# A macaron block on one core: expert weights turned one expert at a time, keys of 64 rows, the subtraction of maxima between the halves of a slot's scores, and loads begun one per slot

### What does this kernel compute?

```python
def ffn(x):                                    # 8 experts, capacity 512 tokens each
    xf = x.reshape(4096, 128)
    scores = softmax(xf @ gate_w.T)
    vals, idx = top_k(scores.T, 512)           # each expert picks its tokens
    y = layernorm(xf[idx]) * ln_w + ln_b
    h = gelu(y @ fc1s[e].T + b1s[e])           # 128 -> 512
    out = (h @ fc2s[e].T + b2s[e]) * vals      # 512 -> 128
    return xf.at[idx].add(out)

def attn(x):                                   # causal, L = 256
    scores = (Q @ K.T + Q . pek[rel]) / sqrt(8)
    attn = softmax(where(causal, scores, -inf))
    out = attn @ V + attn . pev[rel]
    return out @ Wo.T

x = x + 0.5 * ffn(layernorm(x))
x = x + attn(layernorm(x))
x = x + 0.5 * ffn(layernorm(x))
```

### What was edited?

Each expert's weights are turned just before that expert's rows, and its second half follows its first half at once. POOL gathers four experts ahead instead of five. The parts of the query and key terms are reordered so that a load reads neighbouring parts of both; the product of keys reads 64 partitions instead of 128, and one clear on DVE replaces eight on POOL. The subtraction for the slot two before moves in between the two halves of a slot's scores. The nine loads for the next pair are issued after one slot's scores each instead of all at the pair's start. Hunks that only adapt a count are cut.

```diff
@@ -63,8 +63,8 @@
         TERMS = 6
-        Q_PART = (0, 0, 0, 1, 1, 2)
-        K_PART = (0, 1, 2, 0, 1, 0)
+        Q_PART = (0, 1, 2, 0, 1, 0)
+        K_PART = (2, 1, 0, 1, 0, 0)
         RUNS = ((0, 3), (3, 5), (5, 6))
@@ -326,14 +326,15 @@
-        def stacked(pr, r):
+        def stacked(pr, r, spread):
...
                     lanes = slice((TERMS * c + a) * HD, (TERMS * c + b) * HD)
-                    q = qs[c, Q_PART[a], 0:HD, :, bass.ds(pr * PT, PT)]
-                    q = q.unsqueeze(0).to_broadcast([b - a, HD, H, PT])
-                    k = ks[0:b - a, :, :, bass.ds(pr * PT, PT)].rearrange("w d h n -> (w d) h n")
+                    q = qs[c, 0:b - a, :, :, bass.ds(pr * PT, PT)]
+                    k = ks[3 - (b - a):3, :, :, bass.ds(pr * PT, PT)]
+                    if spread:
+                        q, k = (x.rearrange("w d h n -> (w d) h n") for x in (q, k))
                     yield q_st[lanes, r, :, :], q
@@ -368,10 +369,13 @@
+        def weights_read(n, k):
+            return 2 + n * (NAB + NXB) + NXB + k
+
         def part_of(i, w):
...
             if i % 2:
-                return k_part[:, i // 2 % 2, w, :]
+                return k_part[:, i // 2 % 2, 2 - w, :]
             return q_part[:, i // 2 % 2, 512 * w:512 * w + 512]
@@ -462,14 +466,22 @@
                             sp.wait_ge(s_pst[i], 16 * (NP // 2))
-                    elif not last:
-                        sp.wait_ge(s_score, NS * pr)
-                    if not last:
-                        for dst, src in stacked(pr + 1, 1 - r):
-                            sp.dma_start(dst, src).then_inc(s_load[1 - r], 16)
+                    loads = [] if last else list(stacked(pr + 1, 1 - r, True))
+
+                    def load_in(slots):
+                        for s in slots:
+                            if loads:
+                                sp.wait_ge(s_score, NS * pr + s + 1)
+                                sp.dma_start(*loads.pop(0)).then_inc(s_load[1 - r], 16)
+
+                    load_in((0, 1))
                     if not first:
                         store_heads(AV_LATER0, pr - 1, 2 * pr - 2, 1)
+                    load_in((2, 3, 4, 5, 6))
+                    if not first:
                         store_relative(pr - 1)
+                    load_in((7, 8))
+                    if not first:
                         store_heads(AV_LATER1, pr, 2 * pr - 1, 1)
@@ -556,7 +568,7 @@
-                AHEAD = 5
+                AHEAD = 4
                 for e in range(AHEAD):
@@ -564,12 +576,6 @@
                         gather(e + AHEAD)
-                    elif n == 0 and e < E - 1:
-
-                        q, i = 2 * H // 4, e - (E - AHEAD)
-                        pool.memset(k_words[32:64, q * i:q * i + q], 0.0).then_inc(s_zero, 1)
-                        pool.memset(k_words[64:P, q * i:q * i + q], 0.0).then_inc(s_zero, 1)
-                        pool.wait_ge(s_zero, 2 * i + 2)
                 pool.wait_ge(s_sc, 64 * (n + 1) * E)
@@ -694,13 +700,15 @@
-                for k in range(NWB):
-                    act.wait_ge(s_tr, tr + NXB + k + 1)
-                    if k % 2 == 0:
-                        nc.scalar.copy(w1T[:, k // 2, :], tr_bank(tr + NXB + k)).then_inc(s_trf, 1)
-                    else:
-                        nc.scalar.copy(w2T[:, k // 2, :, :],
-                                       tr_bank(tr + NXB + k).rearrange("p (c d) -> p c d", c=NC)).then_inc(s_trf, 1)
+                def weights(e):
+                    k = tr + NXB + 3 * e
+                    act.wait_ge(s_tr, k + 1)
+                    nc.scalar.copy(w1T[:, e, :], tr_bank(k)).then_inc(s_trf, 1)
+                    act.wait_ge(s_tr, k + 2)
+                    nc.scalar.copy(w2T[:, e, :, :],
+                                   tr_bank(k + 1).rearrange("p (c d) -> p c d", c=NC)).then_inc(s_trf, 1)
+
+                weights(0)
                 for e in range(E):
@@ -709,12 +717,13 @@
                                              bias=b1T[:, e * NC + c:e * NC + c + 1]).then_inc(s_g, 1)
-                    if n == 0:
-
-                        if e == 0:
-                            act.wait_ge(s_tr, tr + NAB)
-                            act.wait_ge(s_tab, 16)
-                            act.wait_ge(s_const, 9)
+                    if e + 1 < E:
+                        weights(e + 1)
+                if n == 0:
+
+                    act.wait_ge(s_tab, 16)
+                    act.wait_ge(s_const, 9)
+                    for e in range(E):
                         nc.scalar.copy(q_words[96:P, 4 * e:4 * e + 4],
@@ -837,9 +846,7 @@
-                    read = 2 + n * (NAB + NXB) + k - 1
-                    if k < NAB + 2:
-                        pe.wait_ge(s_trf, read)
+                    pe.wait_ge(s_trf, 2 + n * (NAB + NXB) + k - 1)
                     return tr_bank(tr + k)
@@ -906,16 +913,23 @@
                 pe.wait_ge(s_raw, 64 * (n + 1))
-                for k in range(NWB):
-                    bank, e = bank_of(NXB + k), k // 2
-                    for c in range(NC):
-                        src = raw2[:, e, P * c:P * c + P] if k % 2 else raw1[:, e, c, :]
-                        last = pe.transpose(bank[:, P * c:P * c + P], src, ident)
-                    last.then_inc(s_tr, 1)
+
+                def turn_weights(e):
+                    for w in range(2):
+                        if w and e:
+                            pe.wait_ge(s_yT, n * E + e)
+                        else:
+                            pe.wait_ge(s_trf, weights_read(n, 2 * e))
+                        bank = tr_bank(tr + NXB + 3 * e + w)
+                        for c in range(NC):
+                            src = raw2[:, e, P * c:P * c + P] if w else raw1[:, e, c, :]
+                            last = pe.transpose(bank[:, P * c:P * c + P], src, ident)
+                        last.then_inc(s_tr, 1)
...
                     pe.wait_ge(s_rows[e], 64 * (n + 1))
-                    bank = bank_of(NWB + NXB + e)
+                    pe.wait_ge(s_trf, weights_read(n, 2 * e + 1))
+                    bank = tr_bank(tr + NXB + 3 * e + 2)
                     for j in range(NJ):
@@ -940,16 +954,14 @@
+                turn_weights(0)
                 turn_rows(0)
...
                     if e + 1 < E:
+                        turn_weights(e + 1)
                         turn_rows(e + 1)
-
-                    if 0 < e < E - 1:
-                        second_half(e - 1)
-                    if e >= E - 2:
-                        second_half(e)
+                    second_half(e)
@@ -984,11 +996,11 @@
                 pe.wait_ge(s_rv, 16)
-                pe.wait_ge(s_zero, 8)
+                pe.wait_ge(s_zero, 1)
                 pe.wait_ge(s_parity, E)
...
-                def scores(s, pr, r, turn):
+                def scores(s, pr, r, turn, between):
                     b, q, later = SLOTS[s]
@@ -1002,11 +1014,13 @@
                         for h in range(H):
-                            last = pe.matmul(sc[:, h], k_st[:, r, h, L * b + P * kb:L * b + P * kb + P],
-                                             q_st[:, r, h, q0:q0 + 32],
+                            last = pe.matmul(sc[:, h], k_st[0:64, r, h, L * b + P * kb:L * b + P * kb + P],
+                                             q_st[0:64, r, h, q0:q0 + 32],
                                              start=False, stop=False, skip_group_check=True)
...
                             turn_maxima(s - 1, pr)
+                        if u == 0 and between:
+                            subtract_maxima(s - 2, pr)
                     last.then_inc(s_score, 1)
@@ -1076,9 +1090,7 @@
                     for s in range(NS):
-                        scores(s, pr, r, turn=s >= 1 or not first)
-                        if s >= 2 or not first:
-                            subtract_maxima(s - 2, pr)
+                        scores(s, pr, r, turn=s >= 1 or not first, between=s >= 2 or not first)
                         if s >= 8 or not first:
@@ -1298,7 +1310,7 @@
                 def rows_in(e):
-                    k = NWB + NXB + e
+                    k = NXB + 3 * e + 2
                     dve.wait_ge(s_tr, tr + k + 1)
@@ -1308,15 +1320,15 @@
                 rows_in(0)
-                for e in range(1, E + 1):
-                    if e < E:
-                        rows_in(e)
-                    if e >= 2:
-                        scale(e - 2)
-                scale(E - 1)
+                for e in range(E):
+                    if e + 1 < E:
+                        rows_in(e + 1)
+                    scale(e)
...
+                dve.wait_ge(s_tab, 16)
+                v.memset(k_words[32:64], 0.0).then_inc(s_zero, 1)
                 dve.wait_ge(s_const, 7)
```

(4 more changed lines are left out.)

### What did one profiled run look like?

How to read it: one execution, slowest core, us unless ns; L and a number is a source line. 1 busy time by engine, 2 the same in 40 slices (tenths; PEclk the granted TensorE clock), 3 DMA queues, 4 the chain that set the end, 5 groups by cost and what they waited for, 6 DMA issues and landing times.

```text
span 965.9 us, 29195 instructions
## 1 busy us (share of the span) xinstructions
PE 636.5 (66%) x12366; PEld 516.7 (53%) x12366; DVE 504.7 (52%) x1712; ACT 297.2 (31%) x473; POOL 235.6 (24%) x227
## 2 busy tenths in 40 slices
PE   4512998700733789888898879899972811689640
PEld 3501556500422678777787768788862800357430
DVE  7977222123721567565666557667766777512120
ACT  2390454300522232323232313232332264063210
POOL 2000738884533000000000000014110000346864
PEclk9999999955885599999898979999985555599985
DMA  4272213325355332323222323234342506112322
GB/s 122 59 218 80 53 17 43 34 24 142 132 160 173 92 62 70 59 69 60 69 44 74 52 70 56 65 72 97 75 110 46 175 1 178 24 35 31 45 25 22
DMA packets 99163, 73.27 MB, mean 76 GB/s; under 512 B 26569, under 2 KB 92258, under 8 KB 98914
## 3 DMA queue, kind: packets, MB, share of 16 engines
q1 hardware_dynamic: 85858, 57.01, 23.4%
q0 software_dynamic: 13184, 14.43, 9.2%
HBM read 44.34 MB, written 27.01 MB: 74 GB/s over the span
## 4 chain that ended last, share of the span: by engine, by line
PE 38%; DVE 15%; POOL 14%; issue 11%; ACT 9%; SPq 6%; DMA 5%; DVEq 0%; ACTq 0%; POOLq 0%
PE banks L1002 10%; ACT arena L778 8%; PE banks L1005 7%; POOL x_mid L554 5%; PE banks L1025 5%; POOL out_dram L554 5%; SPq L469 3%; DVE arena L1119 3%; PE banks L1066 2%; PE banks L849 2%; POOL arena L543 2%; PE banks L929 2%; PE banks L913 1%; DMA out_dram<-arena 1%; SPq L440 1%
## 5 line engine op out<-in xcount | busy, mean ns | idle before, releaser
L778 ACT ACTIVATE arena<-banks 128x1024 f32<-128x1024 f32 x96 | 98.3, 1024 | 263.4 <-PE banks L1025 263.4
L1002 PE MATMUL banks<-arena 128*128 128x32 bf16 x3072 | 126.8, 194 | 42.8 <-issue 16.1
L1002 PEld LDWEIGHTS banks<-arena 128*128 128x128 bf16 x3072 | 112.4, 101 | 68.1 <-ACT arena L778 38.7
L1366 DVE TRANSPOSE_TENSOR_REDUCE arena<-banks 128x32 f32<-128x1024 f32 x96 | 120.0, 1250 | 18.1 <-PE banks L1005 13.8
L1005 PE MATMUL banks<-arena 128*128 128x32 bf16 x3072 | 108.6, 178 | 8.6 <-issue 8.6
L1005 PEld LDWEIGHTS banks<-arena 128*128 128x128 bf16 x3072 | 93.6, 97 | 11.3 <-issue 11.3
L543 POOL DMA_INDIRECT arena<-table,arena x64 | 61.5, 961 | 126.2 <-DVE arena L1276 107.7
L607 POOL COPY arena<-arena 128x576 f32 (+1 forms) x8 | 5.3, 668 | 329.6 <-PE banks L1056 329.6
L1382 DVE TENSOR_REDUCE arena<-banks 32x8 f32<-32x64 f32 (+1 forms) x96 | 20.1, 209 | 107.9 <-PE banks L1017 107.8
L710 ACT ACTIVATE arena<-banks,arena 128x512 f32<-128x512 f32 x64 | 44.0, 687 | 85.2 <-PE banks L929 85.2
L1025 PE MATMUL banks<-arena 128*128 128x64 bf16 x1536 | 64.4, 198 | 0.7 <-issue 0.7
(11 more groups left out here) (182 smaller groups left out, 1021.4 us busy)
## 6 DMA issues: line engine op xcount, KB each, us to landing
query_parts<-arena SPq DMA_DIRECT2D x8, 768.0 KB, 6.4
arena<-query_parts SPq DMA_DIRECT2D x16, 384.0 KB
table<-arena SPq DMA_DIRECT2D x2, 2176.0 KB, 9.4
arena<-in_L_ffn_fc2s_dram SPq DMA_DIRECT2D x4, 1024.0 KB, 10.8
arena<-query_parts SPq DMA_DIRECT2D x16, 256.0 KB
key_parts<-arena SPq DMA_DIRECT2D x8, 384.0 KB, 7.0
arena<-key_parts SPq DMA_DIRECT2D x8, 384.0 KB
head_outputs<-arena SPq DMA_DIRECT2D x128, 18.0 KB
```

Of the source, the lines that this page charges most:

```text
L778: nc.scalar.activation(dst, psum[:, 2 * r:2 * r + 2, :].rearrange("p u (h n) -> p u h n", h=H), ACT.Exp, scale=HD ** -0.5).then_inc(s_prob, 1)
L1002: pe.matmul(sc[:, :, 2 * a:2 * a + 2], rel_k[:, y:y + P], q_st[:, r, :, q0 + 2 * a:q0 + 2 * a + 2], start=(a == 0), stop=False, skip_group ...
L1366: step(v.tensor_reduce(mp, psum[:, 2 * (s % 3):2 * (s % 3) + 2, :].rearrange("p u (h n) -> p (u h) n", n=32), AX.X, ALU.max, apply_transpo ...
```

### How long did it take before?

| | us |
|---|---|
| time, median of 3 (range) | 968.02 (967.27 to 972.53) |
| the profiled execution: its own time, its span | 967.66, 965.9 |
| PE, DVE, ACT, POOL busy | 636.5, 504.7, 297.2, 235.6 |
| first expert layer, attention, second expert layer (about, in the trace) | 0 to 228, 228 to 752, 752 to 966 |
| layer 0, POOL: last of the gathers ahead ends, scatters of experts 0, 4, 5, 6, 7 start | 121.4; 136.24, 185.34, 196.47, 207.60, 218.72 |
| layer 1, POOL: last of the gathers ahead ends, scatters of experts 0, 3, 4, 5, 6 start | 858.3; 873.37, 911.23, 921.00, 930.53, 940.25 |
| layer 0: ACT ends reading the last of the 16 turned weight banks | 119.0 |
| experts: ACT reads a turned weight bank, PE turns one; a first half, a second half | 0.60, 0.67; 3.89, 3.59 |

### Faster or slower?

The edit saved 5.1% of the run time.

The kernel after takes 921.22 us (median of 4 runs, 917.28 to 923.29), where the kernel before took 970.08 in the four runs taken in all: a ratio of 0.9492, 95% interval 0.9446 to 0.9539, or 49 us less. Where the executions of a kernel fall into a faster and a slower group, the medians given are of all, the ratios and intervals of the faster group. The profiled execution took 923.29 us with a span of 921.6.

| stretch | before | after | gained |
|---|---|---|---|
| start to the last scatter of layer 0 landed | 227.64 | 214.31 | 13.3 |
| from there to the first partial maxima of the attention | 86.3 | 69.5 | 16.9 |
| first to last partial maxima (96 slots) | 388.8 | 383.1 | 5.7 |
| from there to the end (layer 1 in it) | 263.1 | 254.7 | 8.4 |
| usual distance of two slots | 3.64 to 3.71 | 3.74 to 3.77 | -0.1 |

A forecast was written before the change was run, and what follows sets the result against it. PE's weight turning, then POOL's pace, were taken to bound the expert layers, and PE with waits for ScalarE the attention. 15 + 9 + 25 + 5 = 54 us gave 914 us, 8 times in 10 between 893 and 940.

The forecast's parts named there:

- The experts: Expert layers: one expert's weights turned ahead, first scatter some 12 us earlier; 15 us gained in layer 0, 9 in layer 1.
- The subtraction between the halves: Attention slots: PE no longer waits for ScalarE's exponentials; 25 of 38.7 us gained.
- a wait for VectorE: Attention slots: partial maxima ready 1.70 us after the scores end, so some of PE's 38.7 us returns as this wait.
- The 64-row keys: Key products in the attention: reading 64 partitions instead of 128 was priced at nothing.
- its way to the other side: Attention: PE loses 0.15 us per change between 128-row and 64-row weights, four in 96 slots; 58 us, ending at 972.
- The loads: Attention: loads begun one per slot no longer precede head stores and spare some 3 us PE stalls; 5 us gained.
- the scores: Attention slots: 25 us from PE's waits for exponentials and 5 us from loads begun one per slot, 30 together.

### Why the forecast of 914 us came close, and where its steps missed

**Outcome and main cause.** The change takes 49 us off 970. The largest piece is the expert layers: with their part alone the kernel took 941.98 us, 0.9766 of the time before, about 23 us less (18 to 27 by the interval). The next is the shape of the query loads: with only the first pair's query loads put back to three, two and one separate parts the kernel took 937.56 us, 16 more than the 921.22 after, or 20 by the ratios (0.9703 and 0.9492). The 96 slots of scores gave only 5.7 us in the trace.

**The experts: right, two us short.** Forecast were 15 us in layer 0 and 9 in layer 1, from weights of one expert instead of eight ahead of the first scatter, and from intervals of 12.64 us with gathers and 9.6 without. The trace gives 13.3 and 8.4. The first scatter left at 125.85 instead of 136.24, 10.4 us earlier where 12 were forecast. The missing part is a first half of expert 0 that ran 6.5 us instead of 3.9; in the kernel with the experts' part alone it ran 3.9 and the scatter left at 123.19.

**The subtraction between the halves: right in mechanism, mis-sized in a slot.** Forecast was that PE would stop waiting for ScalarE, for 25 of 38.7 us. The wait fell from 38.7 us to 2.5. The forecast kept 13.7 us back for a wait for VectorE that would take its place, and that came to 3.3. But 0.41 us idle in a slot was not 0.41 to gain: behind a chunk (a group of 32 short matmuls for the outputs) the next weight load started 0.20 us late even when nothing was awaited, and ScalarE's wait had covered that. With keys of 128 rows put back into the kernel after, a slot went from 3.64 to 3.44 us, and the 96 slots from 388.8 to 367.9: 20.9 us, with the loads begun one per slot in it. The subtraction's move was not run by itself.

**The 64-row keys priced at nothing: wrong.** This is the step that failed. Weights of 64 rows among weights of 128 rows make four changes of rows in a slot, and a change cost 0.09 to 0.10 us. In the kernel before, with 64-row keys alone, all four show: the time was 996.95 us, 1.0292 of before, and a slot 4.04 us instead of 3.64. In the kernel after, with the keys back at 128 rows, it was 901.65 us; three of the four changes show there (0.49, 0.21 and 0.49 us against 0.39, 0.12 and 0.39), and the fourth, ahead of the chunk, cost nothing visible (the chunk took 0.99 to 1.01 us with either). They save one clear, which costs nothing visible (with two clears it took 68.2 us from the last landing of layer 0 to the first partial maxima, with one 69.5), and take back 15 us by the traces and about 23 by the ratios (0.9492 against 0.9253, the latter with a wide interval, 0.9164 to 0.9342). The forecast named this as its way to the other side, with 0.15 us a change and 58 us. The mechanism was real, at about two thirds of that price a change, and 15 to 28 us in the whole kernel.

**The loads: one effect missed, one not measured by itself.** Forecast were 5 us for loads begun one per slot, by fewer stalls of PE. The time that PE's matmuls stood idle in the slots with nothing awaited did fall, from 26.6 us to 14.9. But it was 22.7 with the experts' part alone and 26.0 with the keys back at 128 rows, so a reading of one trace is no price for this term, and no run has the old loads begun one per slot. The reordering of the parts, so that a load's parts and lanes are one dimension of 24 or 16 partitions instead of 3 or 2 parts, was not in the sum at all. It gave 16.9 us between the last landing of layer 0 and the first partial maxima of the scores: SyncE's query loads fell from a median of 2.08 us to 0.75, and the longest store of query parts between them from 6.2 to 0.6. The kernel with those loads kept apart shows it: 87.0 us of lead-in against 69.5, with the completions of its first nine loads down from 114 to 70. (With the old loads and only the experts' part it was 84.7 us, at a granted clock of 0.74 against 0.75, so the clock is not the cause.) The Trainium skill says in "DMA: Bandwidth & Descriptors", in the section on why a DMA increments its semaphore by 16 and not by 1, that a transfer uses the largest number of engines up to 16 that divides the outermost dimension on both sides. By that rule the six query loads use 3, 2 and 8 engines before, and 12, 16 and 8 after. The completions counted in the traces agree: by the rule 26 and 72 for the six and 36 for the three key loads, and with one more for each load below 16 engines, 8 and 6 of them, that makes the 70 and 114 of the traces. And beginning them one per slot is what makes the merged form bearable: with all nine merged loads at a pair's start the kernel took 1002.4 us, with PE standing still for up to 10.63 us at a time.

**The sum.** 54 us were forecast and 49 came, because the misses partly cancel, and to that extent the closeness is luck: 17 us at the start of the attention that no term held, against the scores giving 6 instead of 30 and the experts 22 instead of 24. In the trace, which shows 44 us, that is 54 + 17 - 24 - 2, within a microsecond.

### What carries over to other kernels?

Keep the number of weight rows constant through a stretch of short matmuls: reading 64 rows of zeros as well cost at most 0.02 us in sixteen products here (0.48 us of weight loads against 0.46), and a change of rows (0.09 us) costs a quarter of sixteen 32-column products (0.39). Before counting on an idle gap in one engine, ask what else hides in it. Give a transfer an outermost dimension with a large divisor up to 16, on both sides, and check the number of completions in the trace. Then expect that it can hold up other work, and space such transfers out: together they cost this kernel 81 us against one per slot.

### What was not expected of the hardware?

- A merged load moves the same bytes as a split one, but nine of them issued together stopped PE for up to 10.63 us, where with nine split ones its longest such stall was 3.6. In the kernel before, SyncE was itself held up to 8.0 us per load, which spaced them out.
- The first half of expert 0 ran 6.55 us in layer 0 and 6.20 in layer 1 of the kernel after, its eight matmuls at a median of 1.06 us instead of 0.59, though in layer 0 the granted clock was 1.00 from 111 to 118 us, as it was in the kernel with the experts' part alone, where the first half took 3.90 us. It took 5.8 to 6.2 us in layer 0 with the keys at 128 rows, with the loads at the pair's start and with the first query loads kept apart, and in this last kernel 3.89 in layer 1. Why stays open; it costs 2.7 us in layer 0 and 2.3 in layer 1 of the kernel after.
